# Single-head attention in row order, negated scores, right sides on ACT, ELU in two additions, and a plan for each engine, in an eight-core graph transformer kernel

## Chip, cores and metric

One Trainium2 chip, all eight cores, one launch. Every core computes two of the sixteen graphs and writes its own part of the output; no data go from core to core. The time is that of the slowest core, in device microseconds (us), as the median of the runs of a kernel. TensorE's clock has two levels here, 1.2 and 2.4 GHz; the profile prints the granted clock as a share of the upper one.

## The reference

Four layers follow each other, and each is an attention over the graph and a dense part, both behind a layer norm and both added to the residual x. Cut to what matters:

```
x = x + gnn_l(layernorm(x), adj)          # l = 0 also takes the node mask
x = x + ffn_l(layernorm(x))               # 0: Mamba2; 1, 2, 3: a mixture of experts
gnn: Wh = x W;  e_ij = leaky_relu(s1_i + s2_j, 0.2);  e_ij = -9e15 where adj_ij == 0
     out = softmax_j(e) Wh;  l = 0 and l = 2: elu(out);  l = 3: four heads of 32 channels
ffn 1..3: top 2 of 8 experts, gelu(x W1 + b1) W2 + b2, hidden 128, 512, 512
```

A graph has 512 nodes of 128 channels, in fp32.

## The kernel before

A core keeps the residual `X` of its two graphs (b = 0, 1) in SBUF, as four row tiles of 128 nodes each. Every engine has one instruction stream, and semaphores order the engines against each other. Which step stands where in a stream is decided on the host: each stage (attention of layer l and graph b, MoE, Mamba, the set-ups, the casts of expert weights) is cut into numbered steps, `timeline` gives every step a time from the table `TIMES` (starts, paces, and single offsets in `"off"`), and the sorted list is the plan. All four engines walk the same plan, and each issues its part of every step.

The attention of one graph (`gnn_layers`) goes: statistics (DVE L237, L241), reciprocal deviation (POOL L149, L150), normalized rows (DVE L247), their transpose on PE (L360) and its copy on ACT (L176); one product for both score vectors (PE L364), whose two halves are split off by ACT (L182) and DVE (L259, the step LOW); then DVE makes from these rows the left side (L265) and the right side (L267) of a small product, so that PE L351 (called Z below) gives 128 x 512 raw scores s1_i + s2_j in one matmul. Wh is PE L368, copied by ACT L186. For each of the four row tiles: DVE adds the mask and takes the row maximum (L277), DVE does the leaky relu (L284), two small DVE operations (L288 `z_low`, L289 `neg_top`) make minus the row's top from the maximum, ACT takes exp and row sum (L201), PE transposes the tile (L377), ACT copies it (L193), and PE multiplies (L387, called ATTEND). ATTEND holds Wh as the stationary side, so its result is transposed, channels by nodes; when all four tiles are through, ACT copies it (L218) and PE turns it back (L393, the step BACK). DVE then scales by the reciprocal row sums (L294, L298: `att`).

With ELU (l = 0 and 2) ACT makes min(att, 0) and its exp (L223, L225), DVE adds the positive part (L305) and then adds the sum, less one, to `X` (L307). Without it POOL adds `att` to `X` (L168). The MoE head follows for the same graph: m_stats (DVE L525), xn (L535), transpose on PE (L643), router product (L685), the split of xn_T into a high and a low part (DVE L559, L560), the top-2 arithmetic of small DVE operations (L600 to L627), and the transposed combine weights (PE L691, COMBT). Its hidden chunks are three matmuls each (L662 to L664, C below), gelu on ACT (L509), and one to three matmuls (Y) into the output. The first dense part is Mamba: xn at DVE L1055, its transposes at PE L1213, its convolution from PE L1229 on, with weights `wch` cast by ACT (L804) and their low parts `wcl` made by POOL (L799). The low parts of the expert weights are made by POOL too (L1392, L1394).

The set-up of the attention weights (`gnn_setup`) has a part for layer 0 and one for layers 1 to 3; in the latter PE waits for the weights' DMAs (L1457), and DVE's part is nothing but waits for both parts, in the place of the plan where the set-up step stands.

## Time and profile before

| | |
|---|---|
| runs | 576.71, 584.55 and 585.58 us, median 584.55 |
| profiled execution | 578.23 us; span of its slowest core 576.2 us |
| spans of the eight cores | 572.1 to 576.2 us |
| mean granted TensorE clock | 0.906 to 0.915 of 2.4 GHz |
| busy in the span | PE 470.1 (82%), DVE 417.0 (72%), ACT 306.0 (53%), POOL 147.6 (26%) |
| chain that ended last | PE 37% of the span, DVE 8%, ACT 2%, POOL 1%, issue 3% |

The profile is of one core (core 1). Its times start at the first instruction; the 2.0 us between the span and the time of the execution lie around it. A row of a timeline has the start, the duration, the engine, the line, the operation with the tiles that it writes and reads, how many stand together, and in brackets how long the engine had been idle and what released it. Where a duration is in ns it is said.

### The profile page before, as it was taken

What the parts mean: (1) busy time and instruction counts of PE and PEld (TensorE: products, weight loads), DVE (VectorE), ACT (ScalarE), POOL (GpSimd) and SP (SyncE); (2) the same over time, 40 slices, a digit from 0 to 9 for tenths busy, and PEclk for the clock granted to TensorE, in tenths of its full rate; (3) what the DMA queues carried; (4) which work ended last, traced back from release to release, by engine and by line L of the source; (5) the groups of instructions that cost most, each with busy time, mean ns of one, the idle gap of its engine ahead of it and who ended that gap; (6) DMA issues with size and microseconds to landing.
All of it is one profiled execution on the core that took longest, in us unless ns stands there. A gap on an engine that the chain in (4) does not pass through costs nothing.

```text
span 576.2 us, 7532 instructions; the slowest of 8 cores (572.1 to 576.2 us)
## 1 busy us (share of the span) xinstructions
PE 470.1 (82%) x2296; PEld 358.3 (62%) x2296; DVE 417.0 (72%) x1083; ACT 306.0 (53%) x582; POOL 147.6 (26%) x181
## 2 busy tenths in 40 slices
PE   2674769898677698568799999888897899989995
PEld 1464648565366454447588777676674677667884
DVE  3576345786666588857798889978758845998886
ACT  1246336422244254457767676676555695556772
POOL 2123213444203116332100038746512000210000
PEclk9979779898589599797799999789898999999999
DMA  6630000000370243000212132212000021002110
GB/s 170 172 76 1 0 1 1 2 0 1 81 213 0 75 129 92 2 0 2 75 42 52 52 105 65 92 36 62 15 0 2 0 75 39 36 1 75 54 39 18
DMA packets 29463, 28.06 MB, mean 49 GB/s; under 512 B 5056, under 2 KB 20160, under 8 KB 29424
## 3 DMA queue, kind: packets, MB, share of 16 engines
q1 hardware_dynamic: 29424, 27.60, 16.5%
q8 instruction: 18, 0.29, 0.2%
q14 instruction: 21, 0.17, 0.1%
HBM read 26.96 MB, written 0.62 MB: 48 GB/s over the span
## 4 chain that ended last, share of the span: by engine, by line
PE 37%; DVE 8%; issue 3%; ACT 2%; POOL 1%; DVEq 0%; ACTq 0%
PE bank L387 5%; PE bank L662 5%; PE bank L674 4%; PE bank L675 4%; PE bank L676 4%; PE bank L664 4%; PE bank L663 4%; PE bank L377 2%; DVE hl L593 2%; PE bank L351 1%; PE bank L1410 1%; ACT m_h L509 1%; DVE m_scaled_y L572 1%; DVE hh L587 1%; DVE m_acc L578 1%
## 5 line engine op out<-in xcount | busy, mean ns | idle before, releaser
L509 ACT ACTIVATE m_h<-bank,m_b 128x512 f32<-128x512 f32 x144 | 98.2, 687 | 38.0 <-PE bank L664 29.1
L593 DVE TENSOR_TENSOR hl<-m_h,hh 128x512 fp32r<-128x512 f32 x128 | 94.4, 742 | 19.9 <-ACT m_h L509 18.7
L508 ACT ACTIVATE hh<-bank,m_b 128x512 fp32r<-128x512 f32 x64 | 44.2, 690 | 47.6 <-PE bank L664 25.8
L387 PE MATMUL bank<-probT,g_wh 128*32 128x128 f32 (+1 forms) x448 | 65.0, 294 | 0.1
L387 PEld LDWEIGHTS bank<-probT,g_wh 128*32 128x32 f32 (+1 forms) x448 | 54.1, 160 | 7.1 <-issue 6.2
L662 PE MATMUL bank<-m_xh,w1h 128*128 128x512 f32 x128 | 55.9, 437 | 3.0 <-ACT m_h L509 2.9
L277 DVE CUSTOM_DVE_ANT_0 score<-bank,mask 128x512 f32<-128x512 f32 x56 | 38.5, 689 | 27.3 <-PE bank L351 21.9
L674 PE MATMUL bank<-hh,w2h 128*128 128x512 f32 x128 | 52.6, 411 | 4.9 <-DVE hl L593 4.9
L193 ACT COPY probT<-bank 128x512 f32<-128x512 f32 x56 | 32.8, 586 | 42.0 <-PE bank L377 41.9
L377 PE MATMUL bank<-ident,score 128*128 128x128 f32 x224 | 38.5, 299 | 17.6 <-ACT score L201 10.9
L675 PE MATMUL bank<-hl,w2h 128*128 128x512 f32 x128 | 52.0, 406 | 0.0
L663 PE MATMUL bank<-m_xl,w1h 128*128 128x512 f32 x128 | 51.6, 403 | 0.0
L676 PE MATMUL bank<-hh,w2l 128*128 128x512 f32 x128 | 51.6, 403 | 0.0
L664 PE MATMUL bank<-m_xh,w1l 128*128 128x512 f32 x128 | 51.5, 403 | 0.0
L377 PEld LDWEIGHTS bank<-ident,score 128*128 128x128 f32 x224 | 28.5, 152 | 27.4 <-ACT score L201 17.0
L284 DVE SCALAR_TENSOR_TENSOR score<-score 128x512 f32<-128x512 f32 x56 | 41.3, 740 | 0.0
L351 PE MATMUL bank<-g_rhs,g_lhs 128*128 128x512 f32 x56 | 28.6, 523 | 14.7 <-DVE g_rhs L267 9.0
L572 DVE SCALAR_TENSOR_TENSOR m_scaled_y<-bank,m_b,m_w_rows 128x512 f32<-128x512 f32 x42 | 31.3, 746 | 9.4 <-PE bank L676 8.2
L578 DVE TENSOR_TENSOR m_acc<-m_acc,m_scaled_y 128x512 f32<-128x512 f32 x42 | 33.2, 790 | 1.4
L674 PEld LDWEIGHTS bank<-hh,w2h 128*128 128x128 f32 x128 | 24.6, 192 | 13.9 <-DVE hl L593 7.9
L662 PEld LDWEIGHTS bank<-m_xh,w1h 128*128 128x128 f32 x128 | 25.1, 196 | 11.2 <-issue 5.6
L1392 POOL TENSOR_TENSOR w1l<-w_raw,w1h 128x512 fp32r<-128x512 f32 x16 | 21.1, 1321 | 40.7 <-ACT w2h L1383 40.0
(236 smaller groups left out, 950.8 us busy)
## 6 DMA issues: line engine op xcount, KB each, us to landing
m_w_rows<-expert_weights SPq DMA_DIRECT2D x48, 256.0 KB, 3.3
w_raw<-in_L_ffn_W SPq DMA_DIRECT2D x32, 256.0 KB, 4.1
probT<-in_adj SPq DMA_DIRECT2D x2, 1024.0 KB, 9.8
w_tap<-in_L_ffn_conv_w SPq DMA_DIRECT2D x4, 192.0 KB, 5.3
X<-in_x SPq DMA_DIRECT2D x2, 256.0 KB, 6.1
f_w_raw<-in_L_ffn_w SPq DMA_DIRECT2D x8, 64.0 KB, 2.2
f_w<-in_L_ffn_w SPq DMA_DIRECT2D x8, 64.0 KB, 2.3
out<-X SPq DMA_DIRECT2D x2, 256.0 KB, 3.0
```

Of the source, the lines that this page charges most:

```text
L284: nc.vector.scalar_tensor_tensor(score[:, unit % 2, r, :], score[:, unit % 2, r, :], SLOPE, score[:, unit % 2, r, :], ALU.mult, ALU.max)
L377: ins = nc.tensor.transpose(ps(score_bank("pT", n))[:, c * P:(c + 1) * P], score[:, (before // R + h) % 2, r, c * P:(c + 1) * P], ident[:, :])
L387: ins = nc.tensor.matmul(ps(GRAPH_BANK[b])[h * C:(h + 1) * C, r * P:(r + 1) * P], wh[:, b, c, h * C:(h + 1) * C], probT[:, unit % 2, c, r, ...
L508: nc.scalar.activation(hh[:, n % HR, :], ps(env.h_bank[use]), ACT.Gelu, bias=w.b1[l][:, g:g + 1])
L509: nc.scalar.activation(h[:, n % HB, :], ps(env.h_bank[use]), ACT.Gelu, bias=w.b1[l][:, g:g + 1]).then_inc(drained, 1)
L593: nc.vector.tensor_tensor(hl[:, n % HR, :], h[:, n % HB, :], hh[:, n % HR, :].bitcast(F32), ALU.subtract)\
L662: nc.tensor.matmul(ps(env.h_bank[use]), w.w1h[l][:, e, cols], xh[:, b, :], start=True, stop=False)
L663: nc.tensor.matmul(ps(env.h_bank[use]), w.w1h[l][:, e, cols], xl[:, b, :], start=False, stop=False)
L664: nc.tensor.matmul(ps(env.h_bank[use]), w.w1l[l][:, e, cols], xh[:, b, :], start=False, stop=True).then_inc(h_ready, 1)
L674: nc.tensor.matmul(y, w.w2h[l][:, e, c, :], hh[:, n % HR, :], start=c == 0, stop=False)
L675: nc.tensor.matmul(y, w.w2h[l][:, e, c, :], hl[:, n % HR, :], start=False, stop=False)
L676: nc.tensor.matmul(y, w.w2l[l][:, e, c, :], hh[:, n % HR, :], start=False, stop=c == HC - 1).then_inc(y_chunk, 1)
```

## The change

- In layers 0 to 2, which have one head, ATTEND takes the transposed probabilities as the stationary side and Wh as the moving one; the result is in row order already, and L218 and L393 are gone there. What follows (FINISH with `att`, ELU, UPDATE) stands a step earlier. Layer 3 with four heads stays as it was (`turned`).
- The left sides carry a factor of -1 (four small POOL operations in the set-up), so all scores are negative ones: the mask is +2^53, DVE takes minima in place of maxima, exp has a scale of -1, and minus the top comes out of one small operation in place of two (L288 goes, 32 instructions: 24 of one row tile, 8 of a head's four).
- The right side (L267) becomes an Identity activation on ACT, in the step after LOW; the one semaphore of both sides becomes two.
- ELU: DVE adds max(att, 0) to `X` while ACT works on the negative part, and adds the exp less one when that is there. Two DVE operations as before, of which one follows the exp.
- The router's one-hot arithmetic has two operations of 128 x 64 in place of four of 128 x 32.
- DVE does not wait any more for the attention set-ups where they stand in the plan; its waits stand in LOW of layers 0 and 1, and the one for the node mask in the first FINISH.
- Each engine has a plan of its own: the offsets of `"off"` are for all engines or for one, and the starts and paces have new values.

```diff
-MASKED = -float(2 ** 53)
+MASKED = float(2 ** 53)
...
+    def turned(l):
+        return GNN_HEADS[l] > 1
...
+        if k == LOW + 1:
+            if i == 0:
+                eng.wait_ge(env.gnn_consts, env.gnn_consts_total)
+            eng.wait_ge(rows_split, 2 * i + 2)
+            wait(eng, z_ready, env.gnn_tiles(l - 1) + b * GNN_HEADS[l - 1] * R + GNN_HEADS[l - 1] * R if l else 0)
+            nc.scalar.activation(rhs[:, b, :], rows[:, :].bitcast(F32), ACT.Identity, bias=w.row_lo[:, :], scale=w.row_hi[:, :])\
...
-            nc.scalar.activation(own, own, ACT.Exp, bias=neg_top[:, unit % 2, r:r + 1],
+            nc.scalar.activation(own, own, ACT.Exp, scale=-1.0, bias=neg_top[:, unit % 2, r:r + 1],
...
-        if last(l, k, OUT):
+        if last(l, k, OUT) and turned(l):
             eng.wait_ge(out_done, before + T)
-            wait(eng, back_ready, i)
+            wait(eng, back_ready, b)
...
-            wait(eng, att_ready, elu_i)
+            if elu_i > 0:
+
+                pl, pb = (l, b - 1) if b > 0 else (l - 2, B - 1)
+                eng.wait_ge(env.x_done[pb], X_AFTER_GNN[pl])
...
+            if b == 0 and l < 2:
+                eng.wait_ge(env.wa_copied, l + 1)
+            if i == 0:
+                eng.wait_ge(env.gnn_consts, 3)
...
-                                    w.head_hi[heads][:, 0:1], ALU.mult, ALU.add)
-            nc.vector.tensor_scalar(rhs[:, b, :], rows[:, :].bitcast(F32), w.row_hi[:, :], w.row_lo[:, :], ALU.mult, ALU.add)\
-                .then_inc(sides_ready, 1)
+                                    w.head_hi[heads][:, 0:1], ALU.mult, ALU.add).then_inc(left_side, 1)
...
-                                           scale=1.0, scalar=-3.0e38, op0=ALU.add, op1=ALU.max,
-                                           accum_out=z_max[:, unit % 2, r:r + 1]).then_inc(scored, 1)
+                                           scale=1.0, scalar=3.0e38, op0=ALU.add, op1=ALU.min,
+                                           accum_out=z_least[:, unit % 2, r:r + 1]).then_inc(scored, 1)
...
-                                           ALU.mult, ALU.max)
+                                           ALU.mult, ALU.min)
             if top_by_row(l) or r == R - 1:
                 rows_of = slice(r, r + 1) if top_by_row(l) else slice(0, R)
-                chain.link(nc.vector.tensor_scalar(z_low[:, rows_of], z_max[:, unit % 2, rows_of], -SLOPE, None, ALU.mult))
-                nc.vector.scalar_tensor_tensor(neg_top[:, unit % 2, rows_of], z_max[:, unit % 2, rows_of], -1.0, z_low[:, rows_of],
+                nc.vector.scalar_tensor_tensor(neg_top[:, unit % 2, rows_of], z_least[:, unit % 2, rows_of], SLOPE, z_least[:, unit % 2, rows_of],
...
-            eng.wait_ge(back_ready, i + 1)
+            if turned(l):
+                eng.wait_ge(back_ready, b + 1)
+            else:
+                eng.wait_ge(out_done, before + T)
...
+        if last(l, k, ELU) and GNN_ELU[l]:
+
+            eng.wait_ge(out_used, i + 1)
+            nc.vector.scalar_tensor_tensor(X[:, b * N:(b + 1) * N], att[:, b, :], 0.0, X[:, b * N:(b + 1) * N], ALU.max, ALU.add)\
+                .then_inc(att_added, 1)
         if last(l, k, UPDATE) and GNN_ELU[l]:
-
+            eng.wait_ge(att_added, elu_i + 1)
             eng.wait_ge(eneg_ready, elu_i + 1)
-            nc.vector.scalar_tensor_tensor(att[:, b, :], att[:, b, :], 0.0, neg[:, :], ALU.max, ALU.add).then_inc(att_ready, 1)
-            eng.wait_ge(att_ready, elu_i + 1)
-            nc.vector.scalar_tensor_tensor(X[:, b * N:(b + 1) * N], att[:, b, :], -1.0, X[:, b * N:(b + 1) * N], ALU.add, ALU.add)\
...
-                ins = nc.tensor.matmul(ps(GRAPH_BANK[b])[h * C:(h + 1) * C, r * P:(r + 1) * P], wh[:, b, c, h * C:(h + 1) * C],
-                                       probT[:, unit % 2, c, r, :], start=c == 0, stop=c == R - 1)
+                if turned(l):
+                    ins = nc.tensor.matmul(ps(GRAPH_BANK[b])[h * C:(h + 1) * C, r * P:(r + 1) * P], wh[:, b, c, h * C:(h + 1) * C],
+                                           probT[:, unit % 2, c, r, :], start=c == 0, stop=c == R - 1)
+                else:
+                    ins = nc.tensor.matmul(ps(GRAPH_BANK[b])[:, r * P:(r + 1) * P], probT[:, unit % 2, c, r, :], wh[:, b, c, :],
+                                           start=c == 0, stop=c == R - 1)
...
-        if last(l, k, BACK):
-            eng.wait_ge(outT_copied, i + 1)
+        if last(l, k, BACK) and turned(l):
+            eng.wait_ge(outT_copied, b + 1)
...
-            for c in range(2):
-                ins = nc.vector.tensor_tensor(hot[:, c, :, :], w.iota[:, :, :], at_f[:, :, c:c + 1].to_broadcast([P, R, E]), ALU.is_equal)
-            chain.link(ins)
-            for c in range(2):
-                ins = nc.vector.tensor_tensor(hot[:, c, :, :], hot[:, c, :, :],
-                                              weight[:, c, :].unsqueeze(2).to_broadcast([P, R, E]), ALU.mult)
-            chain.link(ins)
+            chain.link(nc.vector.tensor_tensor(hot[:, :, :, :], w.iota[:, :, :].unsqueeze(1).to_broadcast([P, 2, R, E]),
+                                               at_f[:, :, :].rearrange("p r c -> p c r").unsqueeze(3).to_broadcast([P, 2, R, E]), ALU.is_equal))
+            chain.link(nc.vector.tensor_tensor(hot[:, :, :, :], hot[:, :, :, :],
...
+            for heads in (1, 4):
+                nc.gpsimd.tensor_scalar(w.head_lo[heads][:, :], w.head_lo[heads][:, :], -1.0, None, ALU.mult)
+                ins = nc.gpsimd.tensor_scalar(w.head_hi[heads][:, :], w.head_hi[heads][:, :], -1.0, None, ALU.mult)
+            ins.then_inc(consts, 1)
+            eng.wait_ge(consts, 2)
...
-    def dve(eng, k):
-        if k == 1:
-            eng.wait_ge(loaded[1], 16 * len(loads[1]))
-        eng.wait_ge(consts, 2)
-        eng.wait_ge(env.wa_copied, k + 1)
-
-    return load, {"gpsimd": pool, "scalar": act, "vector": dve, "tensor": pe}
+    env.node_mask_loaded, env.node_mask_total = loaded[1], 16 * len(loads[1])
+
...
+        plans = {engine: timeline(gnn_steps, moe_steps, moe_first, mamba_setup_steps, mamba_steps, engine)
+                 for engine in ("gpsimd", "scalar", "vector", "tensor")}
...
-    "set1": 7.122,
-    "set2": 10.988,
...
+    "set1": 7.27,
+    "set2": 7.758,
...
+def timeline(gnn_steps, moe_steps, moe_first, mamba_setup_steps, mamba_steps, engine):
```

Three places show how the streams change. PE at the program's start, before; the rows with `ga` are the set-up's second part, L360 is the transpose of graph 1's rows:

```order
L364 MATMUL bank<-xn_T,gwa 128x512
L1457 MATMUL bank<-ga,gwt 128x128
L1459 MATMUL bank<-ga 128x1
L1457 MATMUL bank<-ga,gwt 128x128
L1459 MATMUL bank<-ga 128x1
L1457 MATMUL bank<-ga,gwt 128x128
L1459 MATMUL bank<-g_bias_col,ga 128x1
L351 MATMUL bank<-g_rhs,g_lhs 128x512
L368 MATMUL bank<-gw,xn_T 128x128 x4
L360 MATMUL bank<-ident,xn_rows 128x128 x4
L351 MATMUL bank<-g_rhs,g_lhs 128x512
L364 MATMUL bank<-xn_T,gwa 128x512
```

PE at the same place, after (L383, L387, L374, L391 are the transpose, the score rows, Z and Wh; L1486 and L1488 the set-up):

```order
L387 MATMUL bank<-xn_T,gwa 128x512
L374 MATMUL bank<-g_rhs,g_lhs 128x512
L391 MATMUL bank<-gw,xn_T 128x128 x4
L1486 MATMUL bank<-ga,gwt 128x128
L1488 MATMUL bank<-ga 128x1
L1486 MATMUL bank<-ga,gwt 128x128
L1488 MATMUL bank<-ga 128x1
L1486 MATMUL bank<-ga,gwt 128x128
L1488 MATMUL bank<-g_bias_col,ga 128x1
L383 MATMUL bank<-ident,xn_rows 128x128 x4
L374 MATMUL bank<-g_rhs,g_lhs 128x512
L387 MATMUL bank<-xn_T,gwa 128x512
```

Z and Wh of graph 0 stand ahead of the set-up now; graph 1 stands behind it as before.

PE where layer 1 goes from attention to MoE, before; from the last ATTEND of graph 1 on:

```order
L387 MATMUL bank<-probT,g_wh 128x128 x8
L393 MATMUL bank<-ident,g_outT 128x128 x4
L643 MATMUL bank<-ident,xn_rows 128x128 x4
L685 MATMUL bank<-m_router,xn_T 128x8 x4
L691 MATMUL bank<-ident,m_comb 8x128 x4
L662 MATMUL bank<-m_xh,f_w1h 128x512
L663 MATMUL bank<-m_xl,f_w1h 128x512
L664 MATMUL bank<-m_xh,f_w1l 128x512
L643 MATMUL bank<-ident,xn_rows 128x128 x4
```

The same place after:

```order
L414 MATMUL bank<-g_wh,probT 128x128 x8
L667 MATMUL bank<-ident,xn_rows 128x128 x4
L709 MATMUL bank<-m_router,xn_T 128x8 x4
L686 MATMUL bank<-m_xh,f_w1h 128x512
L687 MATMUL bank<-m_xl,f_w1h 128x512
L688 MATMUL bank<-m_xh,f_w1l 128x512
L715 MATMUL bank<-ident,m_comb 8x128 x4
L667 MATMUL bank<-ident,xn_rows 128x128 x4
```

The turn back is gone, and a hidden chunk of graph 0 (L686 to L688) stands ahead of COMBT (L715).

DVE in the attention of layer 2, before; the last two row tiles of graph 0 (L277 to L289, and L284 to L289) with the statistics and rows of graph 1 (L237, L241, L247):

```order
L289 SCALAR_TENSOR_TENSOR g_neg_top<-g_z_max,g_z_low 128x1
L237 BN_STATS g_stats<-X 128x6 x4
L241 BN_AGGR g_aggr<-g_stats 128x2 x4
L277 ISA score,g_z_max<-bank,mask 128x512
L277 ISA g_z_max 128x1
L284 SCALAR_TENSOR_TENSOR score<-score 128x512
L288 TENSOR_SCALAR g_z_low<-g_z_max 128x1
L289 SCALAR_TENSOR_TENSOR g_neg_top<-g_z_max,g_z_low 128x1
L284 SCALAR_TENSOR_TENSOR score<-score 128x512
L288 TENSOR_SCALAR g_z_low<-g_z_max 128x1
L289 SCALAR_TENSOR_TENSOR g_neg_top<-g_z_max,g_z_low 128x1
L247 TENSOR_SCALAR xn_rows<-X,g_aggr,g_rstd 128x128 x4
```

The same tiles after (L292, L299, L303), the statistics and rows of graph 1 (L251 to L261), and on to graph 0's `att` and its first addition to `X`:

```order
L292 ISA score,g_z_least<-bank,mask 128x512
L292 ISA g_z_least 128x1
L299 SCALAR_TENSOR_TENSOR score<-score 128x512
L303 SCALAR_TENSOR_TENSOR g_neg_top<-g_z_least 128x1
L299 SCALAR_TENSOR_TENSOR score<-score 128x512
L303 SCALAR_TENSOR_TENSOR g_neg_top<-g_z_least 128x1
L251 BN_STATS g_stats<-X 128x6 x4
L255 BN_AGGR g_aggr<-g_stats 128x2 x4
L261 TENSOR_SCALAR xn_rows<-X,g_aggr,g_rstd 128x128 x4
L308 RECIPROCAL g_rinv<-g_rowsum 128x4
L317 TENSOR_TENSOR att<-bank,g_rinv 128x512
L324 SCALAR_TENSOR_TENSOR X<-att,X 128x512
```

The statistics of graph 1 stood ahead of the third tile of graph 0, and stand behind the fourth now.

## Rows read from the trace of the kernel before

**Rows 1.** Windows: us, then busy of PE, PEld, DVE, ACT, POOL, clock, DMA

```profile
40.00:60.00 20.00, 10.95 (x79) 8.99 (x77) 14.63 (x43) 10.87 (x23) 6.45 (x7) 0.89 0.00 0
180.00:200.00 20.00, 12.62 (x62) 10.27 (x63) 12.52 (x67) 5.75 (x11) 6.47 (x7) 0.72 0.15 54
230.00:260.00 30.00, 16.83 (x87) 13.70 (x88) 21.51 (x56) 14.70 (x28) 10.69 (x9) 0.83 0.00 1
260.00:280.00 20.00, 14.96 (x83) 12.87 (x84) 15.55 (x57) 15.48 (x26) 4.02 (x4) 0.77 0.06 13
280.00:400.00 120.00, 114.58 (x526) 91.02 (x524) 103.93 (x212) 81.26 (x141) 40.75 (x32) 0.94 0.21 65
```

**Rows 2.** Groups by line: count, ns min/median/max, first and last start

```profile
L393 PE MATMUL bank<-ident,g_outT x32: 271/273/328, 43.2 to 489.2; 128*128 128x128 f32 x32
...
L267 DVE TENSOR_SCALAR g_rhs<-g_rows,g_row_hi,g_row_lo x8: 533/540/542, 17.3 to 419.2; 128x512 fp32r<-128x512 f32 x8
...
L288 DVE TENSOR_SCALAR g_z_low<-g_z_max x32: 139/147/166, 27.0 to 463.6; 128x1 f32<-128x1 f32 x24, 128x4 f32<-128x4 f32 x8
...
L307 DVE SCALAR_TENSOR_TENSOR X<-att,X x4: 691/1029/1794, 50.7 to 277.2; 128x512 f32<-128x512 f32 x4
```

**Rows 3.** Timeline, PE at the start: start us, us, [idle before <-releaser]

```profile
19.79 0.80 PE L1457 MATMUL bank<-ga,gwt 128*128 128x128 f32 x2 [4.50 <-DMA g_bias_row<-in_L_gnn_b]
...
22.37 0.77 PE L351 MATMUL bank<-g_rhs,g_lhs 128*128 128x512 f32 x1
...
24.64 0.71 PE L360 MATMUL bank<-ident,xn_rows 128*128 128x128 f32 x4
...
49.33 2.32 PE L387 MATMUL bank<-probT,g_wh 128*128 128x128 f32 x16
...
62.14 0.80 PE L1229 MATMUL bank<-xh,wch 128*128 128x512 f32 x1 [1.86 <-DVE xl L1064]
```

**Rows 4.** Timeline, ACT late in the first attention

```profile
45.92 0.72 ACT L201 ACTIVATE score<-score,g_neg_top 128x512 f32<-128x512 f32 x1
...
47.96 0.72 ACT L201 ACTIVATE score<-score,g_neg_top 128x512 f32<-128x512 f32 x1
```

**Rows 5.** Timeline, DVE behind the first attention

```profile
53.17 0.69 DVE L298 TENSOR_TENSOR att<-bank,g_rinv 128x512 f32<-128x512 f32 x1
55.22 1.45 DVE L305 SCALAR_TENSOR_TENSOR att<-att,neg 128x512 f32<-128x512 f32 x1 [1.36 <-ACT neg L225]
56.71 1.37 DVE L307 SCALAR_TENSOR_TENSOR X<-att,X 128x512 f32<-128x512 f32 x1
```

**Rows 6.** Timeline, POOL at the same place

```profile
54.18 3.35 POOL L799 TENSOR_TENSOR wcl<-w_tap,wch 128x384 fp32r<-128x384 f32 x3
```

**Rows 7.** Timeline, PE between attention and MoE of layer 1

```profile
190.49 1.02 PE L691 MATMUL bank<-ident,m_comb 128*8 128x128 f32 x4 [4.17 <-DVE m_comb L627]
191.16 0.77 PE L662 MATMUL bank<-m_xh,f_w1h 128*128 128x512 f32 x1
...
194.31 1.12 PE L643 MATMUL bank<-ident,xn_rows 128*128 128x128 f32 x4 [1.53 <-DVE xn_rows L535]
```

**Rows 8.** Timeline, ACT in the attention of layer 2, graph 0

```profile
236.66 0.72 ACT L201 ACTIVATE score<-score,g_neg_top 128x512 f32<-128x512 f32 x1 [0.50 <-DVE g_neg_top L289]
...
246.10 0.72 ACT L201 ACTIVATE score<-score,g_neg_top 128x512 f32<-128x512 f32 x1
```

**Rows 9.** Timeline, DVE: the output of that attention

```profile
251.83 0.69 DVE L298 TENSOR_TENSOR att<-bank,g_rinv 128x512 f32<-128x512 f32 x1 [4.70 <-PE bank L393]
```

**Rows 10.** Timeline, PE in layer 2, graph 1, and the MoE's start

```profile
254.40 0.51 PE L351 MATMUL bank<-g_rhs,g_lhs 128*128 128x512 f32 x1 [2.68 <-DVE g_rhs L267]
...
271.08 0.48 PE L662 MATMUL bank<-m_xh,w1h 128*128 128x512 f32 x1
...
278.63 0.77 PE L662 MATMUL bank<-m_xh,w1h 128*128 128x512 f32 x1 [2.92 <-ACT m_h L509]
```

**Rows 11.** Timeline, ACT there: the table between two chunks

```profile
274.56 1.28 ACT L225 ACT_TABLE_LOAD   x1
```

122 lines of the change are left out of this document (79 added, 43 removed).

## The prediction

> **What bounds the kernel now.** I read the windows first [rows 1]. In the long middle stretch, from 280 to 400 us, PE is busy 114.58 of 120 us: there the kernel is a stream of matmuls, and nothing in the change makes this stream shorter. The four stretches above it are the ones with a hole: PE is busy 10.95 of 20 us at 40 to 60, 12.62 of 20 at 180 to 200, 16.83 of 30 at 230 to 260, 14.96 of 20 at 260 to 280. That is 9.05 + 7.38 + 13.17 + 5.04 = 34.6 us without a matmul. These are the places where an attention is worked off tile by tile, and where it hands over to the dense part behind it. There a chain of DVE, ACT and PE steps sets the pace, so an instruction taken out of that chain counts in full, and one taken out of the stream counts as PE time only. What a stretch of chain gains is kept, because the next stream starts so much earlier.
>
> The groups by line [rows 2] give the prices of what goes: a turn back is four L393 of 273 ns, a right side L267 is 540 ns, a small L288 is 147 ns. Then I read the timelines of the four holes, engine by engine, for what releases what.
>
> **The start, up to Mamba's convolution.** PE is held until 19.79 by a DMA (idle 4.50), does the set-up, and only then Z at 22.37, Wh, and the transposes of graph 1 at 24.64 [rows 3]. The new order puts Z and Wh of graph 0 ahead. The DMA does not come earlier, so the set-up stays at 19.79, and graph 1's transposes come where Z stood, at 22.37: 2.27 us earlier. The second graph's tiles then go at the pace of ACT, one exp every 2.04 us (45.92 to 47.96) [rows 4], a pace that the missing 147 ns of L288 does not change, since DVE is ahead. I take 1.6 us of it as reaching the last ATTEND, because DVE now also has `att` of graph 0 to do before the last scores of graph 1 (690 ns, by [rows 5]). That ATTEND now ends at 51.65 (49.33 + 2.32). `att` starts at 53.17, 1.52 us behind; without the copy and the turn it starts some 0.1 behind: 1.4 us. Behind `att` stand relu and exp on ACT, L305 and L307; L307 ends at 58.08 [rows 5]. One of the two now runs beside the exp: 1.45 us less as they were, 0.7 if they had been quick. They were slow because POOL made `wcl` from 54.18 to 57.53 [rows 6]. Sum for this stretch: 1.6 + 1.4 + (0.7 to 1.45) = 3.7 to 4.45; if the second POOL overlap goes as well, 0.7 more. I take 4.2, and 2.5 to 5.2 for the range. The convolution at 62.14 [rows 3] should stand near 58.
>
> **Mamba.** Its instructions stay, and only some casts move into idle time of ACT: 0.
>
> **Layer 1, from attention to MoE.** `att` is earlier by the same 1.4 us in both graphs. For graph 0 that is behind an X update on POOL, so it counts only for what DVE does next. PE then waits 4.17 us for the combine weights, and the first hidden chunk stands behind that wait, at 191.16 [rows 7]. In the new order a chunk stands ahead of it, so up to three matmuls (0.77 each at most) go into the wait, and graph 1's transposes, at 194.31 behind 1.53 us of waiting, come earlier since its statistics now stand ahead of graph 0's last small operations. From below this is the 1.4 us of the turn alone, from above 1.4 + 4.17 = 5.6. The stream behind it needs chunks of both graphs and does not use all of it: I take 3.0.
>
> **Layer 2.** The four tiles of graph 0 take 9.44 us from the first exp (236.66) to the last (246.10) [rows 8], where at the pace of [rows 4] they would take 3 x 2.04 = 6.1. Between them DVE did the statistics of graph 1 and the last sum of the layer before. Now the statistics stand behind the fourth tile: up to 3.3 us. Then `att`: DVE idles 4.70 us before it, for the turn, which itself stands behind a product of graph 1 on PE and behind casts on ACT [rows 9]; without turn and copy it is released by the ATTEND. Of the 4.70 I take 2.0, the 1.4 of the start and 0.6 for what stands ahead of the turn here. That makes 5.3 for `att`. Graph 1's Z at 254.40 waits for the right side behind it [rows 10]: 4.3 earlier, since the right side now stands on ACT behind relu and exp. The MoE head of graph 0 moves with it, and its xn now comes ahead of a POOL pair of casts. PE's first chunk, at 271.08, is ahead of the last transposes now; after it comes a second gap, to 278.63, of 2.92 us [rows 10], while ACT loads the exp table and then gelu's again (1.28 us each, one of them in [rows 11]). These two loads remain, and so does the gap, in part. What counts is when the unbroken stream starts: 4.3 us from graph 1's Z, plus up to 4 of reordering, less what the two loads cost when they now fall into a stream that already runs (2.6). I take 6.0, with 3 from below and 8.5 from above.
>
> **The rest.** Layer 3 keeps its turn; only right sides (540 ns, twice) and eight L288 go from DVE: 1.0 at most 1.5. The router's two small operations fewer and the four POOL operations of the set-up (they lie before 10 us, where POOL waits) are 0. The new work on ACT is the right side, which no row shows as an ACTIVATE of this kind. From below it costs what DVE takes, 540 ns, from above an exp of the same size, 0.72 [rows 4]; I take the second, 0.18 more per graph than now; what DVE is spared by it counts more. The Trainium skill, ScalarE: Activation LUTs, "What ACT_TABLE_LOAD costs", has 186 ns + 0.833 ns per column and 93 ns for each pointer operand; an estimate from it, with 512 columns and two pointers, is 0.80 us for one, and would take 0.1 us per graph from the sum.
>
> **A rule against the change.** L307 takes 691 ns when quick and 1794 ns at most [rows 2], and L305 took 1.45 us while POOL worked on `wcl` [rows 5, 6]. A DVE operation with two tensors from SBUF thus waits for a POOL operation in flight. The Trainium skill, SBUF — State Buffer, "SBUF: two separate sides", says that such a DVE operation and a GpSimd one exclude each other for the whole instruction; by that rule, the trace agrees. Both new additions to `X` are of this kind, as the old were, but the order beside POOL's conversions is a new draw. I deduct 0.7 us (half of 1794 - 691 would be 0.55; one such meeting more on the path, rounded up).
>
> **The sum.** 4.2 + 3.0 + 6.0 + 1.0 - 0.7 = 13.5 us, of 34.6 in the holes. Against the profiled execution, 578.2 us (576.2 of span and 2.0 around it), that gives 564.7. The median of the runs, 584.55, lies 6.3 above that execution, while the fastest run, 576.71, is below it. I take 566, slightly above the sum, since some runs of the changed kernel may also lie high.
>
> **The rivals.**
> *The gain is absorbed (0.22).* Each hole has a second cause just behind the first: the DMA at 19.79, the combine weights (4.17 us), the table loads. If each stretch gives only its lower bound and layer 2's chunk stands in its stream as a new wait, it is 2.5 + 1.4 + 3 + 0 - 0.7 = 6.2: 572. For it speaks that several waits of [rows 7, 10] end on other steps than the removed ones; against it, that turn, copy and L305 lie on the chain in each case.
> *The clock takes it back (0.08).* The granted clock is 0.72 at 180 to 200 and 0.77 at 260 to 280 [rows 1], both behind holes. If the stream restarts earlier but spends the same time at half speed at more places, each matmul there is dearer: one of 128 x 512 takes 0.77 us at 191.16 [rows 7] and 0.48 at 271.08 [rows 10]. Sixteen more of them at the lower level, 1.2 GHz, cost 16 x 0.29 = 4.6: 569. For it speaks the clock of both windows, against it that fewer and shorter holes precede the streams.
> *Slower (0.10).* In layer 2 PE's order is now strict: transposes of graph 0's MoE rows and its first chunks stand ahead of the score transposes of graph 1. If graph 0's rows are late, all of graph 1 waits: its tiles, its `att`, its MoE head. The price is that lateness, once. Every microsecond beyond 13.5 makes the kernel slower than before; it would take a block like the 7.55 us between 271.08 and 278.63 [rows 10] twice, in layers 1 and 2: 564.7 + 15.1 = 580. Against it: the statistics of graph 0 stand a tile earlier on DVE too, and a block must come in both layers.
> *It doesn't do what it says (0.05).* The right side waits on ACT behind an exp and a copy of the other graph, and Z comes no earlier than before: graph 1's Z then loses the 4.3 in layer 2 and 1 at the start: 570.
>
> **How the numbers follow.** The forecast has 0.55, its own range 559 to 570. The range of 8 in 10 reaches to the absorbed case and the clock, and above it by the bounds of the terms: 555 to 577. A change of 2% is about what a measurement of this kernel can tell from none. That is 11.7 us: 572.9 against the median shown, 566.6 against the profiled execution, and I count a forecast between the two as half faster. So 0.45 of the forecast's 0.55 and 0.10 of the rivals' lower ends are faster. Of the rivals with 0.45 in all, 0.07 (the slower one, worse than worked out) lie beyond +2%, and what is left is within. Faster 0.55, within 2% 0.38, slower by over 2% 0.07.
>
> **What would show it.** In the new profile: no L218 or L393 of layers 0 to 2; graph 1's first transposes near 22.4; the convolution at 57.5 to 59 in place of 62.14; the first chunk of layer 1's MoE ahead of the combine weights and near 183; graph 1's Z in layer 2 at 254.40 - 4.2 - 3.0 - 4.3 = 242.9; the stream of layer 2 begun near 265 in place of 278.63; PE's idle time in the four holes down from 34.6 to near 21. It is wrong if Z of graph 1 follows its right side no earlier, if DVE's additions to `X` last over 1.4 us each, or if PE stands before a score transpose with the MoE's instruction as the one it waits for.

## The result and the profile after

The changed kernel takes 571.51 us as the median of four runs (570.31 to 573.74), the kernel before 581.63 on the same chip (576.71 to 585.58, four runs). Run against run the ratio is 0.9885, with a 95% interval of 0.9848 to 0.9921: 1.15%, or 6.7 us, less. The ratio compares fast runs alone and leaves out the slower state that some executions of either kernel fall into, so it gives less than the two medians. The kernel is faster, by half of the 13.5 us that the sum gave and by less than the 2% of a clear gain.

The page of the profiled execution (571.91 us), its first line and the two busiest engines:

```profile
span 570.2 us, 7446 instructions; the slowest of 8 cores (558.5 to 570.2 us)
PE 475.5 (83%) x2272; PEld 361.4 (63%) x2272; DVE 408.8 (72%) x1031; ACT 308.5 (54%) x584; POOL 146.0 (26%) x185
```

PE has fewer matmuls and is busy 5 us longer than before (470.1). The page shows one core of eight, and here this misleads; the spans and clocks of the cores say more:

```profile
core 1: 568.2 us, clock 0.887
core 2: 558.5 us, clock 0.911
core 4: 568.8 us, clock 0.895
core 6: 563.8 us, clock 0.897
core 7: 570.2 us, clock 0.892
```

Before, the eight lay between 572.1 and 576.2 at a clock of 0.906 to 0.915. Now core 2 has gained 16.9 us (575.4 to 558.5), core 7 only 3.3, and by and large the cores with the lower clock have the longer spans. The time is that of the slowest core.

The same stretches as in [rows 1], on core 7:

```profile
40.00:60.00 20.00, 10.92 (x67) 9.72 (x66) 14.24 (x46) 10.40 (x24) 7.65 (x8) 0.79 0.00 1
180.00:200.00 20.00, 14.63 (x75) 11.44 (x74) 14.01 (x68) 7.38 (x14) 7.54 (x8) 0.70 0.11 38
230.00:260.00 30.00, 17.66 (x86) 13.89 (x86) 22.53 (x56) 17.41 (x33) 11.78 (x10) 0.77 0.00 1
260.00:280.00 20.00, 17.48 (x94) 15.32 (x95) 12.92 (x49) 15.29 (x26) 1.21 (x2) 0.84 0.04 12
280.00:400.00 120.00, 111.70 (x547) 87.83 (x546) 107.62 (x220) 81.88 (x145) 42.68 (x36) 0.99 0.23 69
```

The idle time of PE in the four holes is 9.08 + 5.37 + 12.34 + 2.52 = 29.3 us, from 34.6. From 280 to 400 PE does 547 matmuls where it did 526, but that is no faster stream: the window now reaches into layer 3, whose matmuls are shorter (108 of 128 x 128 in place of 80, 367 of 128 x 512 in place of 382).

To see where it came and went I cut each core's trace at ten marks of the program. Chunks are counted from 0 through the MoEs of layers 2 and 3, which have 64 each, so that chunk 64 is the first of layer 3 and chunk 96 its 33rd. Medians over the eight cores, us from the start:

| mark | before | after | gained |
|---|---|---|---|
| Mamba's first convolution | 59.5 | 55.8 | 3.7 |
| layer 1's normalized rows of graph 0 | 148.6 | 147.1 | 1.5 |
| layer 1's first MoE chunk | 189.0 | 183.3 | 5.7 |
| last output of that MoE | 233.1 | 228.1 | 5.0 |
| layer 2's first chunk | 269.1 | 260.3 | 8.8 |
| output product 10 of layer 2's MoE | 295.3 | 285.3 | 10.0 |
| its last output | 401.8 | 389.1 | 12.7 |
| layer 3: chunk 64 | 455.7 | 442.2 | 13.5 |
| chunk 96 | 519.7 | 509.0 | 10.7 |
| end | 574.3 | 566.0 | 8.3 |

By chunk 64 the median core has the 13.5 us, though it lost 2.2 of them in Mamba. Behind that mark the medians give back 5.2: some 3 between chunks 64 and 96, and the rest because cores 0 and 1 take 60.2 us from there to the end, where the other six take 54.2 or 54.3. The slowest core is another 4.2 behind the median one; before it was 1.9.

**The chain at the start.** PE on core 7, as in [rows 3]:

```profile
15.04 0.76 PE L374 MATMUL bank<-g_rhs,g_lhs 128*128 128x512 f32 x1 [2.69 <-ACT g_rhs L192]
...
20.22 0.80 PE L1486 MATMUL bank<-ga,gwt 128*128 128x128 f32 x2 [2.72 <-DMA g_bias_row<-in_L_gnn_b]
...
22.80 1.09 PE L383 MATMUL bank<-ident,xn_rows 128*128 128x128 f32 x4
...
44.12 0.63 PE L400 MATMUL bank<-ident,score 128*128 128x128 f32 x4 [2.18 <-DVE g_z_least L292]
...
49.13 2.00 PE L414 MATMUL bank<-g_wh,probT 128*128 128x128 f32 x16
...
59.12 0.80 PE L1253 MATMUL bank<-xh,wch 128*128 128x512 f32 x1 [2.02 <-DVE xl L1088]
```

And DVE behind the first attention, as in [rows 5], then POOL there, as in [rows 6]:

```profile
51.24 0.69 DVE L317 TENSOR_TENSOR att<-bank,g_rinv 128x512 f32<-128x512 f32 x1 [2.23 <-PE bank L414]
51.96 0.85 DVE L324 SCALAR_TENSOR_TENSOR X<-att,X 128x512 f32<-128x512 f32 x1
53.36 0.86 DVE L329 SCALAR_TENSOR_TENSOR X<-neg,X 128x512 f32<-128x512 f32 x1 [0.54 <-ACT neg L239]
54.15 1.78 DVE L1079 TENSOR_SCALAR xn<-X,aggr,rstd 128x128 f32<-128x128 f32 x4
```

```profile
51.27 3.80 POOL L823 TENSOR_TENSOR wcl<-w_tap,wch 128x384 fp32r<-128x384 f32 x3
```

From the end of the last ATTEND to the convolution it was 62.14 - 51.65 = 10.49 us, now 59.12 - 51.13 = 7.99: 2.5 less, as the sum had it (1.4 for the turn, 0.7 to 1.45 for the ELU). The two additions take 0.85 and 0.86 us. POOL's `wcl` now meets the four normalizations behind them, which take 1.78 us and took 1.10. The last ATTEND starts at 49.13 where it started at 49.33, though graph 1's transposes came 1.84 us sooner: at 44.12 PE stands 2.18 us waiting for DVE, and the turned tiles behind it run slower (the eight L414 at 44.59 take 1.80 us; in layer 1, at the full clock, eight take 1.06).

**Layers 1 and 2**, PE on core 2, the one least held up, against [rows 7, 10]:

```profile
179.94 0.80 PE L686 MATMUL bank<-m_xh,f_w1h 128*128 128x512 f32 x1 [1.07 <-DVE m_xl L587]
...
183.69 1.01 PE L715 MATMUL bank<-ident,m_comb 128*8 128x128 f32 x4 [2.10 <-DVE m_comb L651]
...
243.47 0.47 PE L374 MATMUL bank<-g_rhs,g_lhs 128*128 128x512 f32 x1 [2.71 <-DVE g_lhs L282]
...
257.98 0.49 PE L686 MATMUL bank<-m_xh,w1h 128*128 128x512 f32 x1
```

The wait for the combine weights is 2.10 us (it was 4.17), with three matmuls ahead of it. In layer 2 graph 1's Z stands at 243.47 (242.9 was forecast). That is this core alone, where it stood at 253.25: on the eight it stands at 243.47 to 253.46, in the median 246.7 where it was 252.4, since what Mamba lost lies ahead of it. From 257.98 on the chunks go between the last score transposes; in place of the second gap of 2.92 us the longest wait up to 287 is one of 1.54, for the combine weights.

**Mamba.** Its matmuls are the same, and on four cores of eight it takes the 87 to 89 us that it took on all eight. Here is PE at the wait in question, where a tile's last matmuls follow DVE's `gated`. Core 2 of the kernel before:

```profile
109.83 1.94 PE L1292 MATMUL bank<-xdt,mix 128*128 128x64 f32 x8 [2.40 <-DVE gated L1165]
```

The changed kernel, core 2, then core 4:

```profile
104.49 1.94 PE L1316 MATMUL bank<-xdt,mix 128*128 128x64 f32 x8 [1.84 <-DVE gated L1189]
```

```profile
104.29 1.94 PE L1316 MATMUL bank<-xdt,mix 128*128 128x64 f32 x8 [1.85 <-DVE gated L1189]
```

Two rows alike to 0.01 us. The windows behind them are not (columns as in [rows 1]); core 2, then core 4:

```profile
105.00:115.00 10.00, 9.54 (x41) 6.69 (x41) 6.39 (x20) 2.99 (x9) 5.60 (x10) 0.69 0.00 0
115.00:125.00 10.00, 9.08 (x59) 6.74 (x58) 7.76 (x25) 3.54 (x10) 5.18 (x10) 1.00 0.00 0
125.00:135.00 10.00, 7.78 (x44) 5.17 (x45) 8.33 (x26) 2.65 (x8) 4.15 (x8) 1.00 0.01 2
```

```profile
105.00:115.00 10.00, 9.54 (x34) 6.72 (x33) 6.05 (x18) 3.04 (x9) 5.46 (x10) 0.50 0.00 0
115.00:125.00 10.00, 9.54 (x34) 6.72 (x34) 5.40 (x17) 1.83 (x5) 3.21 (x6) 0.50 0.00 0
125.00:135.00 10.00, 9.54 (x35) 6.99 (x34) 4.02 (x11) 1.83 (x5) 3.56 (x6) 0.50 0.01 2
```

Both clocks fell to 1.2 GHz at the wait. Core 2's was back at 2.4 after 6.8 us. Core 4's stayed low for 34.1 us in which PE is busy 95% of the time and does 34 or 35 matmuls per window in place of 41, 59 and 44. Mamba took 88.8 us on the one and 98.9 on the other. Where the clock fell, against the end of this wait (from the clock records of each core), for all eight:

| core | 0 | 1 | 2 | 3 | 4 | 5 | 6 | 7 |
|---|---|---|---|---|---|---|---|---|
| wait, us | 1.38 | 2.00 | 1.84 | 1.38 | 1.85 | 1.85 | 1.84 | 1.85 |
| fall less end of wait | -0.15 | -0.18 | -0.06 | 0.53 | -0.01 | -0.58 | 0.14 | 1.91 |
| low for, us | 6.8 | 6.8 | 6.8 | 23.9 | 34.1 | 6.8 | 23.9 | 20.5 |
| Mamba, us | 87.0 | 88.9 | 88.8 | 95.3 | 98.9 | 87.6 | 96.2 | 93.5 |

Before, the wait was 1.89 to 2.40 us, and on all eight the clock fell 0.53 to 0.98 us ahead of its end and was low for 6.8 us. In the profiled executions of both kernels and of the first nine experiments and E11 there are 96 cores with this wait. On 62 the clock fell at least 0.03 us ahead of its end: low for 6.8 us each time, Mamba 86.7 to 90.9. On 34 it fell with the end (within 0.02 us) or behind it: on 31 low for 17.1 to 34.1 us, Mamba 92.7 to 98.9; on 3, 3.4 us and 86.5 to 88.2. The length of the wait divides them as well: of the 34 cores on which it was 1.89 to 2.40 us none had a long low stretch, of the 62 on which it was 1.37 to 1.85 us these 31 had.

**The last MoE**, PE at the first transposes of a head (its xn_rows, then `m_xn`). Core 2 of the kernel before:

```profile
504.44 0.51 PE L674 MATMUL bank<-hh,w2h 128*128 128x512 f32 x1 [1.70 <-DVE hl L593]
...
506.96 0.63 PE L649 MATMUL bank<-ident,m_xn 128*128 128x128 f32 x4 [1.11 <-ACT xn_T L492]
...
508.36 0.40 PE L675 MATMUL bank<-hl,w2h 128*128 128x512 f32 x1
```

Core 2 of the changed kernel:

```profile
488.88 0.66 PE L673 MATMUL bank<-ident,m_xn 128*128 128x128 f32 x4 [3.59 <-DVE m_xn L579]
...
490.88 0.63 PE L700 MATMUL bank<-hh,w2l 128*128 128x512 f32 x1
...
496.43 0.63 PE L688 MATMUL bank<-m_xh,w1l 128*128 128x512 f32 x1
...
497.14 0.39 PE L699 MATMUL bank<-hl,w2h 128*128 128x512 f32 x1
```

Before, PE waited 1.70 and 1.11 us with matmuls between, and the clock stayed up. Now it waits 3.59 in one piece, and the next matmuls of 512 columns take 0.63 us until 496.9. Chunks 64 to 96 take 65.8 to 67.4 us and took 63.9.

**Cores 0 and 1** have a third loss. Windows late in the last MoE, core 0, then core 2:

```profile
515.00:565.00 50.00, 47.83 (x184) 39.01 (x183) 36.52 (x62) 28.00 (x44) 0.00 (x0) 0.81 0.13 32
```

```profile
515.00:550.00 35.00, 35.00 (x152) 28.39 (x151) 28.81 (x50) 24.65 (x38) 0.00 (x0) 1.00 0.13 38
```

The granted clock is 0.81 for some 62 us, a matmul of L698 takes 433 ns in place of 398, and the end comes 60.2 us after chunk 96, not 54.2.
### The profile page after: what moved, and what is told of

Same layout as the page of the kernel before. It is cut to its first block, busy times and chain, and to the rows that moved or that the text cites. A ratio compares the mean times of both kernels' runs of the same rounds, so it can differ in the third digit from the quotient of the medians.

```text
span 570.2 us, 7446 instructions; the slowest of 8 cores (558.5 to 570.2 us)
## 1 busy us (share of the span) xinstructions
PE 475.5 (83%) x2272; PEld 361.4 (63%) x2272; DVE 408.8 (72%) x1031; ACT 308.5 (54%) x584; POOL 146.0 (26%) x185
## 4 chain that ended last, share of the span: by engine, by line
PE 32%; DVE 10%; issue 4%; ACT 3%; POOL 1%; POOLq 0%; DVEq 0%; ACTq 0%
PE bank L686 4%; PE bank L411 4%; PE bank L698 4%; PE bank L688 4%; PE bank L699 4%; PE bank L700 4%; PE bank L687 4%; DVE hl L620 3%; PE bank L400 2%; ACT score L224 1%; DVE score L292 1%; ACT m_h L536 1%; PE bank L374 1%; DVE score L299 1%; DVE hh L614 1%
## 5 line engine op out<-in xcount | busy, mean ns | idle before, releaser
L292 DVE CUSTOM_DVE_ANT_0 score<-bank,mask 128x512 f32<-128x512 f32 x56 | 38.4, 685 | 35.3 <-PE bank L374 35.1
L400 PE MATMUL bank<-ident,score 128*128 128x128 f32 x224 | 39.8, 307 | 21.2 <-ACT score L212 9.2
L698 PE MATMUL bank<-hh,w2h 128*128 128x512 f32 x128 | 52.5, 410 | 3.3 <-DVE hl L620 3.3
L686 PE MATMUL bank<-m_xh,w1h 128*128 128x512 f32 x128 | 54.4, 425 | 0.0
L688 PE MATMUL bank<-m_xh,w1l 128*128 128x512 f32 x128 | 51.2, 400 | 0.0
L699 PE MATMUL bank<-hl,w2h 128*128 128x512 f32 x128 | 50.7, 396 | 0.0
L299 DVE SCALAR_TENSOR_TENSOR score<-score 128x512 f32<-128x512 f32 x56 | 43.2, 774 | 0.0
L374 PE MATMUL bank<-g_rhs,g_lhs 128*128 128x512 f32 x56 | 30.8, 567 | 14.7 <-DVE g_lhs L282 7.5
L411 PE MATMUL bank<-probT,g_wh 128*32 128x128 f32 x256 | 35.5, 285 | 0.0
L614 DVE CAST hh<-m_h 128x512 fp32r<-128x512 f32 x64 | 29.1, 454 | 7.8 <-ACT m_h L536 6.9
L698 PEld LDWEIGHTS bank<-hh,w2h 128*128 128x128 f32 x128 | 24.3, 190 | 12.6 <-DVE hl L620 6.8
L414 PE MATMUL bank<-g_wh,probT 128*128 128x128 f32 x192 | 30.9, 318 | 0.0
L411 PEld LDWEIGHTS bank<-probT,g_wh 128*32 128x32 f32 x256 | 26.3, 113 | 6.4 <-issue 6.0
```

What stands on the lines that cost most here:

```text
L292: nc.vector.tensor_tensor_reduce(out=score[:, unit % 2, r, :], in0=ps(score_bank("z", n)), in1=mask[:, b, r * N:(r + 1) * N], scale=1.0, s ...
L299: nc.vector.scalar_tensor_tensor(score[:, unit % 2, r, :], score[:, unit % 2, r, :], SLOPE, score[:, unit % 2, r, :], ALU.mult, ALU.min)
L400: ins = nc.tensor.transpose(ps(score_bank("pT", n))[:, c * P:(c + 1) * P], score[:, (before // R + h) % 2, r, c * P:(c + 1) * P], ident[:, :])
L411: ins = nc.tensor.matmul(ps(GRAPH_BANK[b])[h * C:(h + 1) * C, r * P:(r + 1) * P], wh[:, b, c, h * C:(h + 1) * C], probT[:, unit % 2, c, r, ...
L686: nc.tensor.matmul(ps(env.h_bank[use]), w.w1h[l][:, e, cols], xh[:, b, :], start=True, stop=False)
L688: nc.tensor.matmul(ps(env.h_bank[use]), w.w1l[l][:, e, cols], xh[:, b, :], start=False, stop=True).then_inc(h_ready, 1)
```

## The experiments

Two theories stood at the outset. **A**: the chain steps of the forecast are worth what it said, and the missing microseconds are lost elsewhere, to the clock. **B**: a part of the change costs (the right side on ACT above all), or the gain was absorbed in waits. Each was also timed against the kernel before. "Stage" times are medians of the eight cores of its profile.

**E1: the change without row order.** Turn and copy are back in layers 0 to 2, plans kept.

```diff
-        if last(l, k, OUT) and turned(l):
+        if last(l, k, OUT):
...
-            if turned(l):
-                eng.wait_ge(back_ready, b + 1)
-            else:
-                eng.wait_ge(out_done, before + T)
+            eng.wait_ge(back_ready, i + 1)
```

> The changed kernel with one part undone: in the layers with one head the output is made transposed again, copied by ACT and turned back by PE. The plans are kept. Theory A (the chain at the four handovers): att of each single-head graph starts 1.4 us later than in the changed kernel, Mamba's convolution 1.4 later (57.2 in place of 55.8, median of the cores), and the last MoE's stream 3 to 4 later in all, so an undisturbed core ends near 562 in place of 558.5. Theory B (the low clock decides): the slowest core stays near 571 whatever the chain gains, because some core always has a long stretch at a lower granted clock; the spread of the cores stays over 8 us.

575.79 us, ratio 0.9946 (0.9913 to 0.9979). Layer 1 to its first chunk takes 37.1 us in place of 36.2, layer 2's attention up to its MoE 60.9 in place of 57.7; the least core ends at 562.3, the least of the changed kernel at 558.5. The row order is worth about 4 us in this plan. At the start (core 3) `att` waits 3.57 us for PE in place of 2.23, so the turn costs 1.34 there; yet the convolution comes only 0.6 later in the median. POOL's `wcl` (46.53 to 49.44) is over when the four normalizations begin at 50.64, and these take 1.11 us again in place of 1.78: what made them slow in the changed kernel is that they met it.

**E2: the right side back on DVE.**

```diff
-            nc.scalar.activation(rhs[:, b, :], rows[:, :].bitcast(F32), ACT.Identity, bias=w.row_lo[:, :], scale=w.row_hi[:, :])\
-                .then_inc(right_side, 1)
...
+            nc.vector.tensor_scalar(rhs[:, b, :], rows[:, :].bitcast(F32), w.row_hi[:, :], w.row_lo[:, :], ALU.mult, ALU.add)\
+                .then_inc(right_side, 1)
```

> The changed kernel with the right side made on DVE again. Theory A: Z of graph 1 in layer 2 is within 0.5 us of the changed kernel, the rest the same; an undisturbed core within 1.5 us of 558.5. The rival to it, that the right side on ACT was what let Z come early, expects att of graph 0 and 1 in layer 2 over 2 us later. Theory B: the slowest core near 571.

569.71, ratio 0.9842 (0.9802 to 0.9882), whose interval meets that of the change. The convolution comes 1.8 us sooner, layer 1's MoE takes 1.8 longer (47.1 against 45.3), and layer 3 up to chunk 64 takes 52.1 to 52.5 on all eight cores, where the changed kernel takes 52.9 to 55.8 (here and in E6). Cores without a long Mamba end at 552.8 to 556.9, in E6 at 556.8 to 562.6. So the move to ACT gains nothing, and in this plan it seems to cost such a core some 4 us, which the long Mamba of others hides; that rests on one profile of E2. The activation in the changed kernel:

```profile
L192 ACT ACTIVATE g_rhs<-g_rows,g_row_lo,g_row_hi 128x512 fp32r<-128x512 f32 x8 | 6.5, 810 | 6.5 <-DVE g_rows L276 6.5
```

That is 810 ns, above both of the forecast's bounds, 540 and 720. The estimate of 0.80 us from the Trainium skill (ScalarE: Activation LUTs, "What ACT_TABLE_LOAD costs") was nearer; the trace agrees with that rule.

**E3: ELU's two additions as before**, both behind the exp.

```diff
-            nc.vector.scalar_tensor_tensor(X[:, b * N:(b + 1) * N], att[:, b, :], 0.0, X[:, b * N:(b + 1) * N], ALU.max, ALU.add)\
-                .then_inc(att_added, 1)
...
+            nc.vector.scalar_tensor_tensor(att[:, b, :], att[:, b, :], 0.0, neg[:, :], ALU.max, ALU.add).then_inc(att_added, 1)
+            eng.wait_ge(att_added, elu_i + 1)
+            nc.vector.scalar_tensor_tensor(X[:, b * N:(b + 1) * N], att[:, b, :], -1.0, X[:, b * N:(b + 1) * N], ALU.add, ALU.add)\
```

> The changed kernel with ELU as before: both DVE operations behind the exp. Theory A: X of graph 1 in layer 0 is ready 0.7 us later (1.4 if POOL's conversion lies beside both), so the convolution starts at 56.5 to 57.2 in place of 55.8; layer 2 loses up to 1; an undisturbed core ends at 560. Theory B: the slowest core near 571.

569.26, ratio 0.9841 (0.9788 to 0.9894). From `att` to the convolution it is 8.42 us in place of 7.88: the step is worth 0.5, where 0.7 to 1.45 was forecast, and can't be seen in the time.

**E4: one plan for all engines.** The offsets that belong to single engines are dropped.

```diff
-        if at[0] in ("all", engine):
+        if at[0] == "all":
```

> The changed kernel with the same plan for all engines: the offsets that are for one engine only are left out, all others kept. Theory A, in which the new arithmetic brings most and the order the rest: the first MoE's chunks start 3 us later and layer 2 loses 3 to 5, an undisturbed core ends at 565 to 567. Rival: the engines' own orders bring little, under 2 us, and the operations saved bring the 16. Theory B: the slowest core near 571 if the losses of the chain are under 6.

577.29, ratio 0.9971 (0.9934 to 1.0007): the gain is gone. Layer 1 to its first chunk takes 39.5 us in place of 36.2, layer 3 to chunk 64 takes 60.0 in place of 53.3; the start and layer 2's attention stay as good. PE waits 3.75 us for the combine weights again. Layer 3's part can't be read against the kernel before (54.0), since the common starts and paces were chosen with the offsets.

**E5: the row order alone, in the kernel before** (its old plan).

> The kernel before with one part of the change alone: attention output in row order, so no copy and no turn, in layers 0 to 2; plan and all else as before. Theory A: att is 1.4 us earlier in each single-head graph, the stream of layer 3 starts 3 to 5 us earlier, the time is 573 to 575. Rival: with the old plan the gain stays in waits behind it and the time is 577 to 579.

578.67, ratio 0.9963 (0.9919 to 1.0008), so something between 0 and 4.7 us. Turn and copy are gone, and in the profile nothing is earlier: the convolution stands at 60.1 in the median, layer 2's attention takes 62.1 us. The timeline of DVE says why (core 3):

```profile
51.32 0.87 DVE L1050 BATCH_NORM_STATS2 stats<-X 128x6 f32<-128x128 f32 x4
52.34 0.38 DVE L1054 BATCH_NORM_AGGREGATE aggr<-stats 128x2 f32<-128x6 f32 x4
...
53.04 0.69 DVE L301 TENSOR_TENSOR att<-bank,g_rinv 128x512 f32<-128x512 f32 x1
```

Graph 0's statistics for Mamba stand ahead of graph 1's `att` in DVE's order and now run while the matmul result waits; `att` is where it was (53.17). They stood there in the kernel before too (core 1):

```profile
51.45 0.87 DVE L1043 BATCH_NORM_STATS2 stats<-X 128x6 f32<-128x128 f32 x4
52.47 0.38 DVE L1047 BATCH_NORM_AGGREGATE aggr<-stats 128x2 f32<-128x6 f32 x4
```

The row of `att` in [rows 5] has no idle time in brackets: it was held by DVE's own order, not by the turn. In the changed plan the statistics end at 47.96, DVE idles 2.23 us, and `att` does follow ATTEND. Together with E1: the row order pays in a plan that puts its next steps earlier, and no stage shows a gain from it in the old one. This is the forecast's rival of absorption, true of the old plan.

**E6: the changed kernel once more.**

> The changed kernel itself once more, as the control for the next three on the same chip. Theory B: again some of the eight cores are 93 to 99 us between Mamba's convolution and layer 1's rows, and the others 87 to 89; the slowest core ends 8 us or more behind the fastest. The stretch at a granted clock of 0.81 in the last MoE (two cores, 6 us) was met in one profile of nine; I expect none.

571.89, ratio 0.9827 (0.9733 to 0.9922). Seven cores end at 556.8 to 562.6 with Mamba at 87.0 to 88.9; core 6 ends at 569.0 with 98.9, its clock falling with the end of the wait and low for 34.1 us. One core of eight is enough to set the time.

**E7 to E9: first attempts at the clock.** E7 puts 12 matmuls whose result nobody reads (into a free bank) ahead of the fifth tile of Mamba; E8 moves the first transposes of a last-MoE head a step away from its second ones; E9 is both, with the right side on DVE.

```diff
+FILL = {4: 12}
...
+                if t[0] in FILL:
+                    pe.wait_ge(f_read, env.mamba.front_units)
+                for _ in range(FILL.get(t[0], 0)):
+                    nc.tensor.matmul(ps_f[0][:, 0:P], tri[:, :], ident[:, :], start=True, stop=True)
```

```diff
-        if k == A:
+        if k == (NORM2 if own_ln(l) else A):
...
+        if k == A:
```

> The changed kernel with twelve matmuls of 128 x 128 more, whose result nobody reads, in the one place of Mamba where PE waits long (1.84 us at 102.6 to 104.5 in the changed kernel, for DVE's gated): they fill the wait. Theory B (the low clock decides): the half clock at 104 came behind this wait, lasted 6.8 us on half of the cores and 20.5 to 34.1 on the others; with the wait filled no core has a low stretch of over 7 us between 100 and 130, the two groups of cores fall together, the time from the convolution to layer 1's rows is 87 to 90 us on all cores, and the slowest core drops to 562 to 565. Theory A (only the chain counts): the twelve matmuls cost nothing or up to 1.5 us and the slowest core stays near 570.

> The changed kernel with PE's first transposes in the head of the last MoE a step earlier than the second ones, so that chunks of matmuls stand between them (in both graphs). In the changed kernel PE waits 3.59 us there in one piece, at 485.3 to 488.9, and works 6.8 us at half clock behind it. Theory B: the wait is split or filled, the half clock behind it goes, and the time from the 65th to the 97th chunk (C64 to C96), 67.4 us on an undisturbed core where the kernel before had 63.9, falls back to 64. Theory A: the wait is the head's chain (statistics, reciprocal, rows, twice) and only moves; 67 stays.

> The changed kernel with both of these edits, and with the right side on DVE again, which cost nothing when tried alone. If theory B holds for both edits the slowest core is at 557 to 561, and the spread of the cores under 6 us; if only the chain counts, 568 to 571.

E7 gives 572.47 (0.9859, 0.9796 to 0.9922) and misses: the wait that matters is that of the third tile, and it is still 1.38 to 1.85 us; Mamba is long on three cores. E8 gives 569.74 (0.9803, 0.9685 to 0.9920): chunks 64 to 96 take 64.9 to 65.9 in place of 65.8 to 67.4, and layer 3 to chunk 64 takes 52.0; but Mamba was long on seven cores of eight. E9 gives 574.17 (0.9871, 0.9785 to 0.9958), Mamba long on six. E9 was to be the best and was the slowest of the three: which cores have the long Mamba is drawn anew in each execution, and as long as that is so, gains of two or three microseconds elsewhere drown in it.

**E10: the right wait filled**, 14 unread matmuls ahead of the third tile.

```diff
-FILL = {4: 12}
+FILL = {2: 14}
```

> The changed kernel with fourteen unread matmuls of 128 x 128, this time ahead of the products of Mamba's third tile, where the long wait really is (the twelve of before stood ahead of the fifth tile, behind that wait). In eighty cores looked at, Mamba was long only where the clock fell to its half behind the wait's end. Theory B: with the wait filled the clock does not fall there; all cores take 84 to 88 us from convolution to rows, and the slowest core ends at 560 to 564. Rival: the half clock comes from the whole mixture of short waits around it, falls later and lasts as long; half of the cores stay at 93 to 99.

The times are 564.88, 566.71, 577.61 and 604.71 (median 572.16), too far apart for a ratio; the profiled execution is the one of 564.88. In it Mamba takes 83.5 to 85.6 us on all eight cores. PE on core 2, the filling (a matmul of this kind has two records in the trace) and what follows:

```profile
100.33 3.29 PE L1351 MATMUL bank<-ident,tri 128*128 128x128 f32 x28
103.46 1.00 PE L1317 MATMUL bank<-xdt,mix 128*128 128x64 f32 x8
```

No wait, no fall, and the eight matmuls behind it take 1.00 us instead of 1.94. The window from 80 to 130 us on core 4, changed kernel, then with the filling:

```profile
80.00:130.00 50.00, 46.76 (x209) 34.68 (x207) 29.13 (x81) 18.59 (x44) 17.25 (x29) 0.74 0.00 0
```

```profile
80.00:130.00 50.00, 45.94 (x278) 34.95 (x278) 37.28 (x110) 21.49 (x55) 23.13 (x41) 1.00 0.00 1
```

**E11: the wait made longer** by one DVE copy ahead of `gated`: if a fall ahead of the wait's end is what keeps the low stretch short, more waiting should help.

```diff
+            if n == LATER:
+                nc.vector.tensor_copy(later[:, :], env.zeros[:, :])
```

> The changed kernel with the same wait made longer: one DVE copy of 128 x 512 more, ahead of the gated product on which PE waits. In the kernel before the wait was 1.9 to 2.4 us and the clock fell 0.2 to 1.1 us ahead of its end on all sixteen cores seen. Theory B (a shorter wait makes the clock fall later, behind the wait's end, and stay low): with 2.2 to 2.3 us all or nearly all cores are at 87 to 89.5, 0.4 us of it for the copy, and the slowest core ends at 562 to 566, faster for more work. Rival: the length of that wait is beside the point, and half of the cores stay long.

572.73, ratio 0.9850 (0.9767 to 0.9933). On seven cores the wait is 2.18 to 2.34 us, the clock falls 0.38 to 0.91 ahead of its end, and Mamba takes 87.3 to 89.1. On core 1 the wait is 1.72 us, the fall 0.21 behind it, and Mamba takes 96.1. That agrees with the table, but one long core of eight is also what E6 has without the copy, so E11 by itself proves little. The time did not fall, since here cores 2, 3, 6 and 7 had the clock of 0.81 in the last MoE, and 6 and 7 from 371 us on (up to 72.4 us for chunks 64 to 96).

**E12 to E14: what the change is worth with that wait filled.** E12 is E10 with E8's transposes and the right side on DVE; E13 is the kernel before with E10's filling; E14 is the changed kernel with the filling and E8's transposes, right side on ACT.

> The changed kernel with the fill ahead of the third tile, the split transposes in the last MoE's head, and the right side on DVE. If the fill works the undisturbed core of these edits (near 552 to 556) is every core, and the time is 558 to 561; if it does not, 568 to 571.

> The kernel before with the same fourteen unread matmuls ahead of Mamba's third tile, and nothing else. It tells what the fill is worth without the change. If the clock behind that wait is dear in the old kernel too, all its cores go from 88.7 us between convolution and rows to 84 or 85, and the time falls by 3 to 5, to 573 to 575. Then the gap to the changed kernel with the fill (564.9 in its profiled execution) is what the change is worth when no core is caught: 9 to 11 us. If the old kernel gains nothing, the gap is 13.

> The changed kernel with the fill ahead of the third tile and the split transposes, the right side left on ACT as in the change. Against the run with all three edits (559.95) it tells what the right side on ACT costs: 0 to 1 if it is hidden, 2 to 4 if ACT's 0.80 us and the later Z of graph 1 in layer 0 count (the run with the right side on DVE alone had its convolution 1.8 us earlier in the median). I expect 561 to 564.

| kernel | us | ratio to before (interval) | spans of the cores |
|---|---|---|---|
| E12 | 559.95 | 0.9667 (0.9605 to 0.9728) | 547.5 to 557.8 |
| E13 | 576.09 | 0.9932 (0.9898 to 0.9967) | 568.1 to 573.7 |
| E14 | 560.71 | 0.9672 (0.9638 to 0.9705) | 551.6 to 557.0 |

Mamba takes 83.2 to 85.9 us on all 24 cores, and no clock falls at its wait. E13 and E14 ran on one chip: by their ratios, 0.9932 and 0.9672, the change together with E8's step is worth 2.6% or 15 us. The filling alone is worth 0.7% to the kernel before. E12 and E14 beat both kernels, by 3.3% the one before; on ACT or on DVE, the right side makes no difference here.

## Why the prediction was right or wrong

**Right: what bounds the kernel, and most of the chain steps.** Start: 4.2 forecast, 3.7 measured (median core). Layer 1: 3.0 forecast; 40.4 to 36.2 up to the first chunk, less 1.1 given back in the MoE, is 3.1. Layer 2: 6.0 forecast; 62.1 to 57.7 up to its MoE's output product 10 is 4.4, and the rest of that MoE is 1.2 to 5.7 shorter too, so this was too low. Layer 3 up to chunk 64: 1.0 forecast; 54.0 to 53.3 is 0.7, but two cores here and five of eight in E6 take 55.7 or 55.8, which is 1.7 lost, so this term does not hold. The collision on POOL, deducted at 0.7, came at the normalizations (1.78 - 1.10 = 0.68), not at the additions. That the median core has just the sum's 13.5 at chunk 64 is chance: layer 2 gave 2 more than forecast, and Mamba took 2.2.

**Right in sum, wrong inside: the start.** The forecast took the 1.52 us between ATTEND and `att` as the price of the turn. It was DVE's statistics that filled them (E5), and the 1.4 came true only because the new plan moves these too, for which the forecast had no term. Of the 1.6 us for the earlier second graph 0.2 to 0.5 arrived at the last ATTEND. The text named the cause, graph 0's `att` ahead of graph 1's scores on DVE, and took too little for it: PE's 2.18 us of waiting, and matmuls at the lower clock behind it.

**Wrong: "Mamba ... 0" and "The rest", that is, that a stage whose instructions stay keeps its time.** It does at the same clock only. The wait for `gated` is some 0.5 us shorter now, the fall of the clock moves from ahead of the wait's end to the end or past it, and the low stretch goes from 6.8 to 17 to 34 us on some cores: 5 to 10 us on each of those (88.1 to 95.3, 89.0 to 98.9, 87.6 to 96.2 and 88.9 to 93.5 on cores 3, 4, 6 and 7). In the last MoE a wait in one piece costs 2 to 3.5, and two cores lose 6 more at the clock of 0.81. The forecast had the mechanism as a rival, "The clock takes it back", but put it behind the holes at 180 to 200 and 260 to 280, priced it at 4.6 us and gave it 0.08. It struck in Mamba, where the forecast had counted no hole, and for the slowest core it cost more. From core 1 before to core 7 now, slowest of their profiles, the stages give: start 3.0 gained; Mamba 4.9 lost (88.6 to 93.5); layer 1 4.2 gained and 1.3 lost in its MoE; layer 2 8.1 gained; layer 3 1.7 lost up to chunk 64, 1.8 up to chunk 96, 0.3 gained at the end. That is 6.0 us of span (6.7 in the time) against 13.5 in the sum.

**Missing: the metric.** With its 571.5 the time lies within the wide range and outside the forecast's own 559 to 570. The sum was made on one core, and the time is the largest of eight. Before, the cores lay within 4.1 us; now within 11.7. A loss that strikes more than a third of the cores (31 of 80 with the new plans) misses all eight of a run hardly ever, and none of these ten profiles is without it. It is not the whole of the spread: core 7 also starts late, with its convolution at 59.12 where the median is 55.8, as core 1 did before (62.14 and 59.5). 564.7 was the sum for a core without the long Mamba: cores 2 and 5, with 1.7 us around their spans, would give 560.2 and 564.8. On the page of the slowest core the idle time of the four holes is 29.3 us, where near 21 was to show the forecast right.

**The other rivals.** "Absorbed" described the old plan with the row order (E5), not this change; that its 572 lies next to the measured 571.5 is chance. "Slower" did not occur: graph 1's transposes never stood behind late rows of graph 0. "The right side comes no earlier" is half true: in layer 2 Z is released by the left side now, after a wait as long as before (2.71 us against 2.68), and it comes sooner because all ahead of it does; E2 shows that the move to ACT carried none of that.

**Open** is what sets the clock of 0.81 on pairs of cores (0 and 1 here; 2, 3, 6 and 7 in E11; in no other profile), and why three cores with a late fall were low for 3.4 us only. That the position of the fall against the wait's end decides the length of the low stretch is a pattern in 96 cores, and that a longer wait avoids the long stretch is one too (0 of 34 against 31 of 62); no run sets the position by itself. The 2 to 3.5 us of the last MoE are put down to its wait by the rows and by E8, which takes off 1 to 2 of them. For Mamba, that the wait is the cause is shown by E10, E12, E13 and E14: with it filled, none of 32 cores has the fall or the long stage. Why `gated` comes sooner is read from the rows, not tested: the DVE operation L1147 ahead of it took 0.84 to 0.87 us on the six cores that waited 2.40 before and 0.41 on the two that waited 1.89 and 1.91; the same operation, now L1171, takes 0.41 on all eight.

## What to carry to other kernels

An order of steps that gains on a chain moves every wait behind it, and a stage with unchanged instructions can lose what the chain won: compare stages core by core, with the granted clock beside them, before an edit is judged. Where the time is that of the slowest of several cores, work out what happens to the worst, and fill a known wait of PE with matmuls that nobody reads when it costs the clock. And an instruction taken out of a chain pays only where the plan lets the next step come forward: the same edit was worth about 4 us in one plan, and no stage of the other became earlier by it.

## What was unexpected of the hardware

A shorter wait was dearer than a longer one: of 62 cores that waited 1.37 to 1.85 us half had a long low stretch behind it, of 34 that waited 1.89 to 2.40 none. At 2.40 us on core 2 before, the clock was low for 6.8 us, at 1.85 on core 4 after, for 34.1, with PE busy 95% of that time and matmuls of this stage at half pace throughout. Two cores with the same row, 1.84 and 1.85 us, differed by 10 us in Mamba. Fourteen matmuls more (28 records of the trace, 3.3 us) made Mamba about 4 us shorter than its undisturbed passes had been, in both kernels. And a granted clock of 0.81, between the two levels, held for 62 us on two neighbouring cores while the other two of their die had 1.00.
